# Two-layer graph attention, 16 graphs: f1 as bfloat16 rows added by TensorE, first batches and layer change reordered, x loads paced

### What does this kernel compute?

```python
# x: (16, 512, 128) f32, adj: (16, 512, 512) int32, here 0 or 1; W: (128, 128), a: (256, 1)
h = max(layernorm(x), 0)
# layer 0
g = h @ W
f1 = g @ a[:128];  f2 = g @ a[128:]
e = leaky_relu(f1[:, :, None] + f2[:, None, :], 0.2)
att = softmax(where(adj > 0, e, -9e15), axis=1)
x = x + elu(att @ g)
# layer 1
h = max(layernorm(x), 0)
e_k = leaky((h * a_k) @ h.T)              # k = 0..3, for adj == k + 1
alpha = sigmoid(where(adj == k + 1, e_k, -max_float))
x = x + alpha @ h + bias
```

### What does the change do?

f1 is no longer added to the penalty in SBUF. DVE copies f1 and 4 f2 out of PSUM; POOL takes from f1 the upper half of its float32 bits (a bfloat16 number), from the remainder again, and keeps three such parts (`remainders`). PE turns the parts to rows (`feature_rows`: one matmul of 16 columns by 128), DVE copies the rows to SBUF, and for each 128x128 block PE adds two bfloat16 matmuls in PSUM: the turned penalty, and `pick` times the rows, which sums the three parts of that chunk's f1 on all partitions. The tile `arg`, POOL's and ACT's work on it and the 16 float32 transposes of a batch are gone. The first adjacency load is issued before the constants are made; a load of x for batch b waits until the moments of batch b - 4 + 1 are merged; the orders on all engines are redone for the first batches, in the steps of layer 0, and around the change of layer.

```diff
@@ sync
                 if b >= RING:
+                    sp.wait_ge(mv, b - RING + 1)
                     sp.wait_ge(x_in[b % RING], 16 * (b // RING))
@@ gpsimd
+            load_adj(0)
             nc.gpsimd.memset(ident[:, :], 0.0).then_inc(consts, 1)
...
+            def make_pick():
+                for i, k in enumerate((0, 2, 3)):
+                    if i:
+                        pool.wait_ge(pick_sb, i)
+                    nc.gpsimd.affine_select(out=picks[:, :], in_=picks[:, :], compare_op=ALU.not_equal, fill=1.0,
+                                            base=-k * C, pattern=[[-1, C]], channel_multiplier=1).then_inc(pick_sb, 1)
+                pool.wait_ge(pick_sb, 3)
+                nc.gpsimd.tensor_copy(pick[:, :, :], picks[:, :].unsqueeze(2).to_broadcast([4 * C, C, P])).then_inc(
+                    pick_sb, 1)
...
-            def arguments(b):
-                q = b % 2
-                pool.wait_ge(pen0, b + 1)
+            def remainders(b):
                 pool.wait_ge(f_sb, b + 1)
-                if b >= 2:
-                    pool.wait_ge(s_ps, C * (b - 1))
-                for c in range(C - 1):
-                    last = nc.gpsimd.tensor_scalar(arg[:, q, c, :], pen[:, q, c, :], f_cols[:, q, c, 0:1], 1.0,
-                                                   ALU.add, ALU.mult)
-                last.then_inc(arg_sb, 1)
+                nc.gpsimd.tensor_tensor(f_cols[:, b % 2, 2, :], f_cols[:, b % 2, 0, :], upper(b % 2, 0),
+                                        ALU.subtract).then_inc(r1_sb, 1)
+                pool.wait_ge(r1_sb, b + 1)
+                nc.gpsimd.tensor_tensor(f_cols[:, b % 2, 3, :], f_cols[:, b % 2, 2, :], upper(b % 2, 2),
+                                        ALU.subtract).then_inc(r2_sb, 1)
@@ vector
+            features(0)
+            normalise_early(1)
             penalty(0)
-            normalise_early(1)
             moments(2)
             merge(2)
+            feature_rows(0)
+            normalise_early(2)
             for s in range(-1, 2 * B):
...
                 if has(t):
                     leaky(t, 2)
+                if has(t + 1) and 0 <= t < B - 2:
+                    feature_rows(t + 1)
+                if has(t):
+                    leaky(t, 3)
+                if t == B - 1:
+                    transposed_parts(1)
+                    scale_h(t)
...
-                if has(t):
+                if has(t) and t < B - 1:
                     scale_h(t)
@@ scalar
                 if has(t):
                     exponentials(t, 0)
+                    arguments(t, 2)
                 if has(t + 2):
                     features(t + 2)
+                if u in (-2, -1, 1):
+                    high(u + 2)
                 if has(t):
-                    arguments(t, 2)
                     arguments(t, 3)
-                if has(t + 1):
-                    last_sum(t + 1)
-                if has(t):
-                    exponentials(t, 1)
+                    for c in range(1, C):
+                        exponentials(t, c)
@@ tensor
+            def feature_rows(b):
+                pe.wait_ge(r2_sb, b + 1)
+                nc.tensor.matmul(f_rows_ps(b), uppers(b % 2), ident_bf[:, :], start=True, stop=True,
+                                 skip_group_check=True).then_inc(fT_ps, 1)
+
             def arguments(b, c):
                 if c == 0:
-                    pe.wait_ge(arg_sb, b + 1)
-                    pe.wait_ge(arg3_sb, b + 1)
+                    pe.wait_ge(pen0, b + 1)
+                    pe.wait_ge(fT_sb, b + 1)
                 if C * b + c >= 2:
                     pe.wait_ge(leaky0, C * b + c - 1)
                 for ci in range(C):
-                    last = nc.tensor.transpose(ps[:, c % 2, ci * P:(ci + 1) * P], arg[:, b % 2, ci, c * P:(c + 1) * P],
-                                               ident[:, :])
+                    at = ps[:, c % 2, ci * P:(ci + 1) * P]
+                    nc.tensor.matmul(at, pen[:, b % 2, ci, c * P:(c + 1) * P], ident_bf[:, :], start=ci == 0, stop=False,
+                                     skip_group_check=True)
+                    last = nc.tensor.matmul(at, pick[:, ci, :], f_rows[:, b % 2, :], start=False, stop=ci == C - 1,
+                                            skip_group_check=True)
                 last.then_inc(s_ps, 1)
...
             rows_to_columns(0)
+            features(0)
+            feature_rows(0)
+            pe.wait_ge(pick_sb, 4)
             for s in range(-1, 2 * B + 1):
...
                     arguments(t, 0)
                     arguments(t, 1)
-                if has(t + 1):
+                if has(t + 1) and t >= 0:
                     features(t + 1)
-                if s + 2 < 2 * B and s <= B:
+                if has(t):
+                    arguments(t, 2)
+                if s < B:
                     rows_to_columns(s + 2)
                 if has(t):
-                    arguments(t, 2)
                     arguments(t, 3)
+                if has(t + 1) and t >= 0:
+                    feature_rows(t + 1)
+                if s == B:
+                    rows_to_columns(s + 2)
                 if has(u):
                     products(u, 0)
-                if has(t - 1):
-                    weigh(t - 1, 0)
-                    weigh(t - 1, 1)
-                if has(u):
                     products(u, 1)
                 if has(t - 1):
-                    weigh(t - 1, 2)
-                    weigh(t - 1, 3)
-                if s + 2 < 2 * B and s > B:
+                    for c in range(C):
+                        weigh(t - 1, c)
+                if B < s < 2 * B - 2:
                     rows_to_columns(s + 2)
```

More of the change, by code:

```diff
@@ L26, in build @@
     WIDE = D + 2
+    SLOT = WIDE + 2
     RING = 4
@@ L58, in build @@
         minus_one = sb("minus_one", [P, 1])
+        picks = sb("picks", [4 * C, C], BF16)
+        pick = sb("pick", [4 * C, C, P], BF16)
         minus_half = sb("minus_half", [P, C])
@@ L70, in build @@
         pen = sb("pen", [P, 2, C, N], BF16)
-        f_cols = sb("f_cols", [P, 2, C, 2])
-        arg = sb("arg", [P, 2, C, N])
+        f_cols = sb("f_cols", [P, 2, 4, C])
+        f_rows = sb("f_rows", [4 * C, 2, P], BF16)
         hT = sb("hT", [P, 2, N])
@@ L94, in build, with h_bank, f_rows_ps, halves @@
         psO_rows = psO.rearrange("p (c d) -> p c d", c=C)
+        def h_bank(b):
+            return 2 + 2 * (b % 2)
         def h_wide(b):
-            first = 2 + 2 * (b % 2)
-            return ps[:, first:first + 2, :].rearrange("p k (c e) -> p (k c) e", c=2)
+            first = h_bank(b)
+            return ps[:, first:first + 2, 0:2 * SLOT].rearrange("p k (c e) -> p k c e", c=2)
         def totals(b):
-            return h_wide(b)[:, :, WIDE:WIDE + 1].rearrange("p c o -> p (c o)")
+            return h_wide(b)[:, :, :, WIDE:WIDE + 1]
+        def f_rows_ps(b):
+            return ps[0:4 * C, h_bank(b), 2 * SLOT:2 * SLOT + P]
+        def halves(t):
+            return t.rearrange("p (k c) d -> p k c d", k=2)
+        def upper(q, k):
+            return f_cols[:, q, k, :].bitcast(BF16)[:, 1::2]
+        def uppers(q):
+            return f_cols[:, q, :, :].rearrange("p k c -> p (k c)").bitcast(BF16)[:, 1::2]
         def out1(b):
             return ps[:, (4, O_BANK)[b % 2], :]
+        def due(s, ahead):
+            return range(s + ahead + (s > B), min(s + ahead + (s >= B), 2 * B - 1) + 1)
         def flat(t):
             return t.rearrange("p c d -> p (c d)")
-        weights_in, params_in, consts, WT_ps, WT_sb, wa_ps, wide_sb, bias_sb, warmed = sems(
-            "weights_in params_in consts WT_ps WT_sb wa_ps wide_sb bias_sb warmed")
+        weights_in, params_in, consts, WT_ps, WT_sb, wa_ps, wide_sb, bias_sb, pick_sb, warmed = sems(
+            "weights_in params_in consts WT_ps WT_sb wa_ps wide_sb bias_sb pick_sb warmed")
         x_in = [sem(f"x_in{q}") for q in range(RING)]
@@ L114, in build @@
         bn, mv, lm, ve, rstd_sb, xn_sb, xT = sems("bn mv lm ve rstd_sb xn_sb xT")
-        hT0, h_ps, f_sb, pen0, arg_sb, arg3_sb = sems("hT0 h_ps f_sb pen0 arg_sb arg3_sb")
+        hT0, h_ps, f_sb, r1_sb, r2_sb, fT_ps, fT_sb, pen0 = sems("hT0 h_ps f_sb r1_sb r2_sb fT_ps fT_sb pen0")
         s_ps, relu0, leaky0, prob0, inv_sb, hn_sb, o_ps0, elu_exp, elu_sum, rows0 = sems(
@@ L129, in build @@
         g_codes, g_pens = codes[:, 0, :, :], [codes[:, 1 + k, :, :] for k in range(KINDS)]
-        WEIGHTS, PARAMS, CONSTS = 3, 5, 6
+        WEIGHTS, PARAMS, CONSTS = 3, 5, 7
         block = ctx.enter_context(nc.Block())
@@ L178, in _, with load_adj @@
         def _(pool):
+            def load_adj(b):
+                if b >= RING:
+                    pool.wait_ge(adj_in[b % RING], 16 * (b // RING))
+                pool.dma_start(codes[:, b, :, :], dram_batch(adj_rows, b)).then_inc(adj_in[b % RING], 16)
+            load_adj(0)
             nc.gpsimd.memset(ident[:, :], 0.0).then_inc(consts, 1)
@@ L182, in _ @@
```

(144 more changed lines are left out.)

### What did one profiled run look like?

How to read it: one execution, slowest core, us unless ns; L and a number is a source line. 1 busy time by engine, 2 the same in 40 slices (tenths; PEclk the granted TensorE clock), 3 DMA queues, 4 the chain that set the end, 5 groups by cost and what they waited for, 6 DMA issues and landing times.

```text
span 279.7 us, 6026 instructions
## 1 busy us (share of the span) xinstructions
PE 248.3 (89%) x1989; PEld 221.4 (79%) x1989; DVE 214.2 (77%) x609; ACT 218.6 (78%) x387; POOL 208.9 (75%) x336
## 2 busy tenths in 40 slices
PE   0627799999999999998889899999999999999991
PEld 0526799999999999998667788888888888888880
DVE  2746569999999999999957887887978878766431
ACT  2127689999999999999817998888888888888880
POOL 4487659999999998887771799788797987874110
PEclk9999599999999999999999999999999999999998
DMA  5999952555454544000000001111111001111121
GB/s 139 233 230 236 230 80 24 80 66 76 71 78 73 74 78 70 2 5 0 0 2 0 2 0 40 40 39 40 37 40 37 24 17 40 39 40 37 39 77 40
DMA packets 26529, 17.32 MB, mean 62 GB/s; under 512 B 1665, under 2 KB 26497, under 8 KB 26497
## 3 DMA queue, kind: packets, MB, share of 16 engines
q0 software_dynamic: 8448, 8.39, 20.1%
q1 hardware_dynamic: 17616, 8.46, 10.9%
q10 hardware_dynamic: 432, 0.07, 0.2%
HBM read 21.11 MB, written 4.19 MB: 90 GB/s over the span
## 4 chain that ended last, share of the span: by engine, by line
PE 53%; ACT 22%; DVE 11%; issue 7%; POOL 2%; DMA 1%; ACTq 0%; DVEq 0%; POOLq 0%
PE ps L711 21%; PE ps L696 16%; ACT prob L521 9%; ACT logit L505 7%; PE ps L679 5%; PE ps L671 4%; DVE hn L342 4%; PE ps L633 3%; PE ps L660 3%; ACT arg L513 2%; PE ps L649 2%; ACT hT L528 2%; DVE stats L299 1%; DMA rows<-in_x_dram 1%; POOL rstd L204 1%
## 5 line engine op out<-in xcount | busy, mean ns | idle before, releaser
L216 POOL TENSOR_SCALAR xn<-rows,less_mean,rstd 128x128 f32<-128x128 f32 x116 | 67.2, 591 | 0.2
L711 PE MATMUL ps<-h,prob 128*128 128x128 f32 x512 | 60.0, 275 | 1.6 <-ACT prob L558 1.0
L383 DVE TENSOR_TENSOR logit<-ps,logit 128x1024 f32<-128x1024 f32 x32 | 39.1, 1224 | 28.6 <-ACT logit L551 28.6
L671 PE MATMUL ps<-hn,prob 128*128 128x128 f32 x512 | 60.8, 277 | 0.0
L696 PE MATMUL ps<-h_parts,ah_parts 128*128 128x512 f32 x192 | 60.1, 421 | 0.2 <-DVE hn L342 0.2
L711 PEld LDWEIGHTS ps<-h,prob 128*128 128x128 f32 x512 | 58.4, 192 | 1.9 <-issue 1.9
L671 PEld LDWEIGHTS ps<-hn,prob 128*128 128x128 f32 x512 | 59.1, 194 | 0.4 <-issue 0.4
L551 ACT ACTIVATE logit<-ps 128x1024 f32<-128x1024 f32 x32 | 32.7, 1024 | 23.1 <-PE ps L679 23.1
L505 ACT ACTIVATE logit<-ps,f_cols 128x512 f32<-128x512 f32 x64 | 41.0, 692 | 10.6 <-PE ps L660 10.5
L347 DVE CUSTOM_DVE_ANT_0 logit<-ps,logit 128x512 f32<-128x512 f32 x64 | 42.4, 679 | 7.7 <-ACT logit L505 7.6
L521 ACT ACTIVATE prob<-logit,neg_top 128x512 f32<-128x512 f32 x64 | 45.1, 736 | 1.6 <-DVE neg_top L347 1.6
(11 more groups left out here) (55 smaller groups left out, 340.8 us busy)
## 6 DMA issues: line engine op xcount, KB each, us to landing
codes<-in_adj_dram POOLq DMA_DIRECT2D x16, 512.0 KB, 5.9
rows<-in_x_dram SPq DMA_DIRECT2D x16, 256.0 KB, 7.0
out_dram<-res SPq DMA_DIRECT2D x16, 256.0 KB, 2.2
W_ext<-in_L_gnn_W_dram ACTq DMA_DIRECT2D x1, 64.0 KB, 2.6
gate<-in_L_gnn_a_dram SPq DMA_DIRECT2D x4, 0.5 KB, 6.1
bias_rows<-in_L_gnn_bias_dram SPq DMA_DIRECT2D x1, 64.0 KB, 6.3
a_cols<-in_L_gnn_a_dram ACTq DMA_DIRECT2D x2, 0.5 KB, 3.8
```

What stands on the lines that cost most here:

```text
L216: last = nc.gpsimd.tensor_scalar(xn[:, q, c, :], rows[:, n % B, c, :], less_mean[:, q, c:c + 1], rstd[:, q, c:c + 1], ALU.add, ALU.mult)
L383: nc.vector.tensor_tensor(logit[:, two, :], ps[:, two, :], logit[:, two, :], ALU.add).then_inc(leaky1, 1)
L671: last = nc.tensor.matmul(psO[:, ci * D:(ci + 1) * D], prob[:, b % 2, c, ci * P:(ci + 1) * P], hn[:, c, :], start=(c == ci == 0), stop=(c ...
L711: last = nc.tensor.matmul(out1(b)[:, ci * D:(ci + 1) * D], prob[:, b % 2, c, ci * P:(ci + 1) * P], h2[:, b % 4, c, :], start=(c == ci == 0 ...
```

### How long did it take before?

| | us |
|---|---|
| median of 3 (lowest to highest) | 280.18 (279.85 to 282.5) |
| the profiled execution's own time | 281.49 |
| its span in the trace | 279.7 |
| PE busy | 248.3 (89%) |
| PEld busy | 221.4 (79%) |
| ACT busy | 218.6 (78%) |
| DVE busy | 214.2 (77%) |
| POOL busy | 208.9 (75%) |

### What was expected?

The prediction took TensorE, nearly alone, to bound layer 0, with TensorE busy throughout layer 1. It summed 280.2 - 2.8 (14 batches) - 3 (start) - 2 (layer change) = 272.4 us, range 265.5 to 277.5.

### Did it help?

| | before | after |
|---|---|---|
| median, us | 281.34 (279.85 to 282.5) | 337.42 (335.33 to 344.2) |
| the profiled execution's own time, us | 281.49 | 335.33 |
| its span, us | 279.7 | 333.6 |

What follows compares the result with a forecast made beforehand.

Steps and rivals of the forecast that it cites:

- the 32 that replace them: Layer 0 batch, TensorE: 32 bfloat16 matmuls replace sixteen float32 transposes, priced at 1.92 us against 2.08.
- The transposes: Layer 0 batch, TensorE: eight float32 transposes take 1.04 us, so the sixteen removed take 2.08 us.
- 0.1 us to be won on TensorE: Layer 0 batch: TensorE's small gain from replacing transposes by bfloat16 matmuls, put at 0.1 us.
- The wait for the divided g: Before layer 0's feature matmuls: 0.27 us wait shrinks; with TensorE's gain, 0.2 us for each of 14 batches, 2.8 us.
- VectorE was named as the limit: Layer 0 batch: VectorE gets a small copy more and, at 6.55 us a batch before, limits the gain.
- The first batches: At the start: GpSimd sums gone, features and first adjacency load put first, argument matmuls begin before 19.10 us; 3 us won.
- The fast rate: At the start: an earlier busy TensorE may reach its fast rate sooner; given no size, left to the range.
- The layer change: Between layers: ScalarE is busy only 7.07 of 15 us, so the new order should win 2 us.
- layer 1 should keep its time: Layer 1: TensorE is busy throughout and the change takes no work from it there, so no gain.
- The rival that was named: Layer 0: f1's longer path leaves TensorE waiting 0.5 us in 14 batches, nothing won at the ends; 287 us, slower chance 0.09.

### Why was the prediction wrong?

**Main cause of the outcome.** The kernel went from 281.3 to 337.4 us because the 16-row f1 matmuls alternate with 128-row penalty matmuls on TensorE, 32 in each batch of layer 0. At each change of the row count the next matmul starts 0.16 us after the last instead of 0.06, 51 us over the 512. With the f1 operands padded by zeros to 128 rows, and nothing else changed, the kernel took 283.9 us: 53.5 of the 56 us are gone. With padding to 64 rows it took 336.0 us (one execution), so 64 rows among 128 cost as much as 16. With 16 rows kept but four like matmuls in a row it took 291.2 us, so it is the alternation and not the narrow matmul. A change cost about 0.10 us at the full clock, for rows (16 and 64 beside 128) and for columns (16 beside 128). The Trainium skill, "TensorEngine Tiling (Array Packing)", section Key Properties, has a rule that fits: "Changing tiling mode (not just tile) drains the TensorE". The traces agree with it if a matmul with fewer rows or columns counts as another tiling mode, which no run here shows by itself.

**The step that failed.** The prediction priced "the 32 that replace them" at 1.92 us a batch, by four bfloat16 matmuls that took 0.24 us. That row is of layer 1, where each group of four has 128 rows throughout; half of the new ones have 16, and they alternate. The 32 took 32 x 0.16 = 5.1 us, and a batch 10.38 us instead of 7.15. The shape in the diff (`[4 * C, C, P]`: 16 partitions) was the sign that the row was not of the same form.

**The transposes were mis-sized too.** Eight float32 transposes were counted as 1.04 us, the length of their merged row. From the first to the start of the next group it is 0.88 us (90.91 to 91.79 in the kernel before), so sixteen are 1.76 us; the 32 padded matmuls are 1.78. There was no 0.1 us to be won on TensorE. (By the prediction's own figures the difference was 2.08 - 1.92 = 0.16 us; and 0.24 us is a length in the chain of waits, 1.04 us one in the timeline, so the two were not of one kind.)

**The wait for the divided g.** The prediction counted 0.2 us a batch, because the divided g would come sooner once ScalarE ends its exponentials sooner. With padding in rows and columns it did: TensorE's wait before the features fell from 0.42 to 0.22 us, counted from start to start. A batch took 7.15 us all the same, as before, because TensorE's own work grew by 0.2 us, which the sum had at nothing: the new matmul that turns f1 to rows takes 0.06 us, and the features and the weighing each take 0.05 us more until the bfloat16 matmuls behind them start. The other half of the wait stayed, because the division now waits for TensorE's own weighing, which reads the one tile of divided g (3.5 us of waits in eleven batches; before, the wait was for ScalarE, 2.0 us).

**The new matmul that turns f1 to rows** was left out of the sum, and VectorE was named as the limit instead. With its 16 columns it cost TensorE 0.24 us a batch more than with 128. VectorE, padded in rows and columns, was busy for 18.50 of 20 us, about as much as before (18.33), and waited for TensorE before each division, so it was not the limit, if close to it.

**The first batches: right, once the matmuls are padded.** The forecast was 3 us. The first argument matmul starts at 16.2 us in the padded kernel and at 19.1 before, and the features of the fourth batch at 36.59 against 39.32. The fast rate also came sooner, which the prediction left to the range: from 30 to 34 us the granted clock is 0.79 padded and 0.50 before. The kernel as changed had lost all this again by then (44.61). Its argument matmuls start 0.22 us apart from 16 to 36 us, against 0.11 for the padded ones at the half rate, and the first 32 weighing matmuls take 5.84 us against 3.84.

**The layer change: wrong sign.** The forecast was 2 us won. In the padded kernel the way to layer 1's first product is 1.5 us shorter than before (14.0 against 15.5 us from the last features), but GpSimd then splits rows that VectorE delivers late before it normalises those that TensorE needs. TensorE stands for 3.24 us, its granted clock falls to 0.51, and layer 1 takes 141.1 us to the end instead of 138.1. The kernel as changed has the same wait, 3.25 us, and its layer 1 takes 142.8 us, so "layer 1 should keep its time" failed too. With GpSimd's old order back and the columns padded it takes 137.1, and from the last features to the end it is 151.0 us instead of 153.6. So in the traces the forecast 2 us were there, behind a wait that the averages of a stretch could not show. The times are less kind: this kernel took 278.4 us and the kernel before, run beside it, 280.5, so 2 us were won where the forecast had 5 for the first batches and the layer change together.

**The rival that was named**, TensorE waiting 0.5 us a batch for the longer path of f1, did not come: TensorE was busy 20.0 of 20 us, and with padding no wait of it between 40 and 120 us is for the rows of f1. The slow side came by a cause that the prediction did not name.

### What carries over to other kernels?

Price a matmul by a row with the same rows, columns and neighbours, and from start to start, not by merged lengths; where a matmul with fewer rows or columns must stand among full ones, as 16 or 64 rows or 16 columns here, pad it with zeros or group it. Padding won 53 us here and grouping 46. When an engine is relieved, ask what its waiter will wait for next: here a single-buffered tile kept half of the wait, and small growth of the engine's own work took back the other half. After reordering for a transition, look for the one operation that is now queued behind a late input.

### What did the runs show of the hardware that was not expected?

A full matmul of 128x128 bfloat16 beside others of its kind starts every 0.06 us, whether its 128 rows hold data or zeros; one that changes the number of rows or columns in use starts 0.15 to 0.16 us after its neighbour, on the way in and on the way out. 64 rows are no better than 16. The extra hardly depends on the rate. From 16 to 18 us, where the steps are those of the half rate, alternating matmuls start 0.22 us apart and like ones 0.11, so a change costs 0.11 us there. That is near the length of one weight load of the alternating matmuls (0.10 us in both places).

In the first batches the granted clock and the lengths disagree. In the kernel after, the granted clock of 28 to 42 us is given as 1.00 (windows view), while the chain of waits has eight feature matmuls there that take twice what they do later (1.09 us at 170.9):

```profile
28.00:42.00 14.00, 14.00 (x70) 10.59 (x71) 5.99 (x23) 6.45 (x15) 8.11 (x18) 1.00 0.45 90
```

```profile
29.93 2.03 PE ps L714 x8
```

Why the clock row does not show this was not tried.

The granted clock also fell where TensorE was not waiting. In the kernel after, from 163 to 167 us, it was 0.57 with TensorE busy for 4.00 of 4 us and no idle time before; the 32 weighing matmuls there took 5.47 us instead of 3.84. No run shows what brought it on.
